# Gated cross-attention, two layers with experts on 8 cores: attention scores from four row groups of TensorE on masked queries, in place of queries restacked through DRAM

## The chip, the cores and the metric

The program runs on the 8 NeuronCores of one Trainium2 chip. The cores share nothing: each gets 128 sequences of 64 tokens by 128 features, rolled so that its own 1,024 tokens come last, does the first layer's attention for all 8,192 tokens, and keeps the rest of the work to its own tokens. Time is device time of the slowest core, in microseconds (us). TensorE, VectorE, ScalarE and GpSimd stand in the rows as PE (PEld for its weight loads), DVE, ACT and POOL; SP is the queue that issues most DMAs. Every engine takes its instructions in the order in which they are written, and waits where a semaphore has not reached its count.

## What is computed

Only the first attention matters here; two expert layers and a second attention follow it and stay as they are.

```
x  = x + tanh(g_xattn[0]) * attention(layernorm(x), ctx, ctx)      # 16 heads of 8 features
q  = (queries @ Wq + bq).reshape(N, L, H, D);  k, v likewise from ctx
sm = einsum('nlhd,nshd->nlhs', q, k) / sqrt(D);  sm = softmax(sm, axis=1)   # over the queries l
attn = einsum('nlhs,nshd->nlhd', sm, v).reshape(N, L, H*D) @ Wo + bo
x  = x + tanh(g_ffn[0]) * experts_0(layernorm(x));  x = x + tanh(g_xattn[1]) * delays_1(...);  x = x + ... experts_1(...)
```

Products of float32 values are made from float16 halves (a high part and what it leaves over): high x high, low x high and high x low.

## The kernel before, in words

**Groups and tiles.** `attention` works through 16 groups of 512 tokens (8 sequences), each of 4 tiles of 128 tokens (2 sequences): 64 tiles n, with t = n mod 4. Each engine has a `body(i, t, n)`, called for i = -4 to 17 and t = 0 to 3; the order of the `if`s in it is the order of the engine's work. Within it, a group is prepared two groups ahead (`has(i + 2)`), and a tile passes through the engines over several calls.

**A group's preparation.** ScalarE and GpSimd split x and ctx into halves (`x_high`, `x_low`, `c_high`, `c_low`). TensorE centres x (`centre`), sums squares (`variance`), makes keys (`k_proj`), queries (`q_proj`) and values (`v_proj`). VectorE scales the queries (`q_scale`), and `q_high`, `k_high` (ScalarE), `q_low`, `k_low` (VectorE) split them into halves in the tile `qk16`, features on partitions.

**The restacking.** A score is a sum over 8 features of one head. The kernel stacks three variants (query high with key high, low with high, high with low) on 96 partitions: SP stores `qk16` to DRAM (`qk_scratch`, two DMAs a group), waits for them, and loads `QM` in 12 DMAs of 8 partitions each (`stack`, L180 and L189): for each of 4 sets of four heads the queries of one head stand on that head's 8 rows only, beside zeros written once at the start (a memset, L508). ScalarE's queue loads `KS` in 3 DMAs (`stack_keys`, L398).

**A tile.** `score(n)` (L267) makes 8 matmuls of 96 rows, 64 keys and 256 (head, query) columns into one of two score buffers of two PSUM banks each; two at a time go to different halves of the columns of the array. `peaks` (VectorE, L530) takes maxima over the queries, `shift` (TensorE, L277) subtracts them, `exps` (ScalarE, L404) makes exponentials, `halves` (GpSimd, L469) and `sums` (VectorE, L536) add them up, `inverse` (L542) inverts, `scale_v` (GpSimd, L478) scales the values by that, `pv` (TensorE, L293) multiplies them with the exponentials, `o_high` and `o_low` (L414, L548) split the result, `x1` (TensorE, L305 to L312) projects it and adds x, and `see` (L552) and `logits` read that. `score(n + 2)` needs the buffer that `exps(n)` has read; `x1(n)` needs `o_low(n)`. GpSimd splits weights of the second layer as well (`WFL`, L490, groups 1 to 9).

**What sets the order around the change.** The hand-written bodies, the two score buffers, and for each group the chain `q_low`, store to DRAM, 12 loads, first `score`.

Of the kernel before, what the change touches and what calls it, by code (L numbers as in the profile page):

```python
# [17 lines left out]
TG = 512  # L18
# [34 lines left out]
x_loaded0 x_loaded1 ctx_loaded0 ctx_loaded1 zeroed q_done k_done v_done v_out qk_stored stacked0 stacked1  # L53
# [32 lines left out]
def has(j):  # L86

    return 0 <= j < G
# [8 lines left out]
def attention(nc, sem, P, W, xg, cg, X, SC, STATS, WR, WH, WL, WFH, WFL, ins, scratch):  # L97


    with ExitStack() as ctx:  # L100
# [27 lines left out]
        qk_stored, stacked = sem("qk_stored"), [sem("stacked0"), sem("stacked1")]  # L128
# [10 lines left out]
        STACK = 16 * (NVAR * HQ + NVAR)  # L139
# [22 lines left out]
        def _(sp):  # L162
# [12 lines left out]
            def stack(j):  # L175
                p = j % 2
                need(sp, stacked[p], STACK * (j // 2))
                for c, low in ((1, k_lo), (0, q_lo)):
                    sp.wait_ge(low, j + 1)
                    nc.sync.dma_start(scratch[p, c].rearrange("h w t -> w h t"), qk16[:, c]).then_inc(qk_stored, 16)  # L180
                sp.wait_ge(qk_stored, 32 * j + 32)
                need(sp, scored, TPG * (j - 1))
                if j == 0:
                    sp.wait_ge(zeroed, 1)
                for var_, half in enumerate((0, 1, 0)):
                    src = scratch[p, 0, half].rearrange("(g h d) t -> h d g t", g=QG, h=HQ)
                    for hh in range(HQ):
                        a = 32 * var_ + DH * hh
                        nc.sync.dma_start(QM[a:a + DH, p, :, hh, :], src[hh]).then_inc(stacked[p], 16)  # L189

            for i in range(-4, G):
# [6 lines left out]
                if has(i + 1):  # L198
                    stack(i + 1)
# [7 lines left out]
        def _(pe):  # L207
# [74 lines left out]
            def pv(n):  # L282
                b = n % 2
                if n == 0:
                    pe.wait_ge(zeroed, 3)
# [36 lines left out]
            def body(i, t, n):  # L322
                if t == 3 and has(i + 2):
                    v_proj(i + 2)
# [1541 lines left out]
```

## Time and profile before

| what | value |
|---|---|
| two runs, us | 557.27 and 554.6, median 555.94 |
| the profiled execution, us | 560.39 |
| its span on the slowest core (core 1), us | 558.7 (the other cores 545.2 to 555.5) |
| TensorE, VectorE, ScalarE, GpSimd busy over the span | 79%, 74%, 62%, 58% |
| attention: first and last score matmuls | 38.3 to 260 us |
| granted TensorE clock, 80 to 240 us | 1.00 |
| DMA, 80 to 240 us | 157 GB/s, 61% of the DMA engines' time |

The profile is of one execution of the slowest core. In the rows further down a row of a timeline gives the start and the duration in us, the engine, the line of the kernel, the operation with its output and inputs, how many instructions were merged (x8), and in brackets how long the engine sat idle just before, and for whom. A row of groups gives after the bar the busy time in all, the mean time of one in ns, and the idle time before them with what ended it. Matmuls are pipelined: one starts long before the one in front has ended, so the spacing of starts is what a matmul costs in a stream.

### The profile page before, as it was taken

To read this page: it belongs to the slowest core of one execution; us is meant where nothing else is said; L and a number is where in the kernel's file an instruction comes from. 1 tells how busy PE (TensorE), PEld (TensorE's weight loads), DVE (VectorE), ACT (ScalarE), POOL (GpSimd) and SP (SyncE) were. 2 spreads that over 40 slices of the span, in tenths; PEclk is the share of its full clock that TensorE was granted. 3 is DMA by queue.
4 is the path that set the end of the run, shared out by engine and by line. 5 is a ranking of instruction groups with operands and counts; after the bars stand their busy time and mean duration, and the time that the engine had idled before them with its cause. 6 is when DMAs were issued, how large, how long until landed. Compare 5 with 4: busy or idle time off the path is not lost. (4 is left out here: it accounts for less than half of the span.)

```text
span 558.7 us, 13600 instructions; the slowest of 8 cores (545.2 to 558.7 us)
## 1 busy us (share of the span) xinstructions
PE 442.8 (79%) x5193; PEld 249.3 (45%) x5193; DVE 415.9 (74%) x824; ACT 344.0 (62%) x631; POOL 325.7 (58%) x317
## 2 busy tenths in 40 slices
PE   1547899999998998988568898899666487589986
PEld 1212455555555554555323343344222255367764
DVE  5725598898888887887479989876992419558876
ACT  3326587787787777754279689889713137144454
POOL 2104588888887668865127567666760018069862
PEclk9977699999999999998689899999867589699999
DMA  4265356656666666330001012105301100199500
GB/s 108 75 161 148 106 147 172 172 157 167 169 156 132 141 170 179 112 98 2 8 16 38 2 44 65 46 6 224 113 0 40 22 0 0 18 201 238 156 19 19
DMA packets 40736, 53.72 MB, mean 96 GB/s; under 512 B 6320, under 2 KB 28704, under 8 KB 40672
## 3 DMA queue, kind: packets, MB, share of 16 engines
q1 hardware_dynamic: 33760, 46.57, 30.4%
q10 hardware_dynamic: 6912, 6.29, 5.3%
q8 instruction: 41, 0.67, 0.5%
q14 instruction: 23, 0.19, 0.1%
HBM read 43.76 MB, written 9.08 MB: 95 GB/s over the span
## 5 line engine op out<-in xcount | busy, mean ns | idle before, releaser
L530 DVE TENSOR_REDUCE mx<-P 128x16 bf16<-128x1024 f32 x64 | 77.6, 1212 | 32.7 <-PE P L267 30.6
L469 POOL TENSOR_TENSOR zh<-ES 128x512 f32<-128x512 f32 x64 | 82.1, 1282 | 14.2 <-ACT ES L404 13.9
L865 POOL TENSOR_TENSOR HL<-HS,HH 128x1024 f16<-128x1024 f32 (+1 forms) x30 | 56.0, 1869 | 30.3 <-ACT HH L827 30.3
L404 ACT ACTIVATE ES<-P 128x1024 f32<-128x1024 f32 x64 | 65.5, 1023 | 13.1 <-PE P L277 11.7
L1490 POOL TENSOR_TENSOR f_ac<-f_au,CB 128x512 f32<-128x512 f32 x32 | 47.2, 1501 | 24.9 <-DMA CB<-c_dram 18.6
L478 POOL TENSOR_TENSOR VV<-v,rz 128x256 f32<-128x256 f32 x64 | 39.7, 621 | 29.6 <-DVE rz L542 27.0
L267 PE MATMUL P<-QM,KS 96*64 96x256 f16 x512 | 43.3, 294 | 16.8 <-DMA QM<-qk_scratch 13.4
L826 ACT ACTIVATE HS<-P,WR 128x512 f32<-128x512 f32 x72 | 51.7, 718 | 0.9 <-PE P L732 0.9
L827 ACT ACTIVATE HH<-P,WR 128x512 f16<-128x512 f32 x72 | 52.1, 724 | 0.0
L414 ACT ACTIVATE OH<-P 128x128 f16<-128x128 f32 x64 | 17.6, 274 | 53.4 <-PE P L293 50.4
L457 POOL TENSOR_TENSOR x<-xg,x 128x512 f16<-128x512 f32 x16 | 18.6, 1161 | 48.8 <-ACT x L351 48.8
L277 PE MATMUL P<-mx,w_minus 128*128 128x512 bf16 x128 | 40.8, 402 | 6.4 <-DVE mx L530 6.1
L1591 DVE TENSOR_TENSOR f_hl<-f_ac,f_hh 128x512 fp32r<-128x512 f32 x32 | 36.1, 1142 | 11.3 <-ACT f_hh L1439 11.3
L293 PE MATMUL P<-ES,VV 128*32 128x64 f32 x2048 | 44.0, 229 | 0.1
L536 DVE TENSOR_REDUCE zz<-zh 128x16 f32<-128x512 f32 x64 | 42.9, 671 | 0.0
L267 PEld LDWEIGHTS P<-QM,KS 96*64 96x64 f16 x512 | 24.4, 114 | 41.4 <-issue 22.3
L1431 ACT ACTIVATE f_silu<-P 128x512 f32<-128x512 f32 x34 | 20.4, 599 | 29.9 <-PE P L1366 28.0
L748 PE MATMUL P<-HH,WH 128*128 128x512 f16 x72 | 29.7, 413 | 10.4 <-DVE HL L957 10.4
L293 PEld LDWEIGHTS P<-ES,VV 128*32 128x32 f32 x2048 | 33.3, 114 | 7.9 <-issue 1.4
L732 PE MATMUL P<-XH,WH 128*128 128x512 f16 x72 | 28.5, 396 | 5.2 <-POOL XL L876 4.3
L931 DVE TENSOR_SCALAR_CACHE_REDUCE cmp_<-SC,trial 128x512 f32<-128x512 f32 x45 | 31.2, 742 | 0.0
L957 DVE TENSOR_TENSOR HL<-HS,HH 128x512 f16<-128x512 f32 (+1 forms) x17 | 25.3, 1489 | 7.4 <-ACT HH L827 7.4
(326 smaller groups left out, 1316.3 us busy)
## 6 DMA issues: line engine op xcount, KB each, us to landing
qk_scratch<-qk SPq DMA_DIRECT2D x32, 256.0 KB, 4.4
CB<-c_dram SPq DMA_DIRECT2D x32, 256.0 KB, 8.0
QM<-qk_scratch SPq DMA_DIRECT2D x192, 32.0 KB
KS<-qk_scratch ACTq DMA_DIRECT2D x48, 128.0 KB
WR<-in_experts SPq DMA_DIRECT2D x9, 514.5 KB, 3.4
xg<-in_xT SPq DMA_DIRECT2D x16, 256.0 KB, 4.9
cg<-in_ctxT SPq DMA_DIRECT2D x16, 256.0 KB, 5.3
WR<-in_experts SPq DMA_DIRECT2D x8, 384.0 KB, 4.0
```

What stands on the lines that cost most here:

```text
L267: last = nc.tensor.matmul(S[n % 2][64 * hh:64 * hh + 64, u, 256 * half:256 * half + 256], KS[:, p, g, c0:c0 + 64], QM[:, p, g, :, c0:c0 + 64],
L277: last = nc.tensor.matmul(S[n % 2][:, u, :].rearrange("p (h l) -> p h l", l=L), W["minus"][:], mx[:, n % 2, HB * u:HB * u + HB].unsqueeze( ...
L293: last = nc.tensor.matmul(BO[b][32 * jq:32 * jq + 32, L * u:L * u + L], VV[:, b, u, jq, hg:hg + 2].rearrange("p g e d -> p (g e d)"), ES[: ...
L404: nc.scalar.activation(ES[:, n % ERING], s, ACT.Exp, scale=DH ** -0.5 / WSCALE ** 2).then_inc(exped, 1)
L469: nc.gpsimd.tensor_tensor(zh[:, n % ZRING], e[:, :, 0:L // 2], e[:, :, L // 2:L], ALU.add).then_inc(halved, 1)
L478: nc.gpsimd.tensor_tensor(VV[:, b, :, :, 0:3:2].rearrange("p u q g e d -> p (u q) g (e d)"), v32[:, j % VRING, 2 * t:2 * t + 2].rearrange( ...
L530: nc.vector.tensor_reduce(mx[:, n % 2], S[n % 2].rearrange("p u (h l) -> p (u h) l", l=L), AX.X, ALU.max).then_inc(maxed, 1)
L536: nc.vector.tensor_reduce(zz[:, b], zh[:, n % ZRING], AX.X, ALU.add).then_inc(summed, 1)
L826: nc.scalar.activation(HS[:, u, c, :], P[:, c, :], ACT.Gelu_apprx_tanh, bias=bias).then_inc(gelu_done, 1)
L827: nc.scalar.activation(HH[:, u, c, :], P[:, c, :], ACT.Gelu_apprx_tanh, bias=bias).then_inc(act_hi, 1)
L865: nc.gpsimd.tensor_tensor(HL[:, n % 2, hs], HS[:, n % 2, hs], HH[:, n % 2, hs], ALU.subtract).then_inc(low_back, 1)
L1490: nc.gpsimd.tensor_tensor(ac[:, n % RC, :], au[:, n % RA, :], CB[:, m % RB, k % CQ, :], ALU.mult).then_inc(weighted, 1)
```

## The change

The queries and keys no longer pass through DRAM. `k_high` and `k_low` write the keys' halves into `K16`, `q_high` and `q_low` the queries' halves into `q16`, and VectorE multiplies `q16` by a column of zeros and ones for each of the four heads of a row group (`mask_half`): four TENSOR_SCALAR instructions of 128 x 512 float16 for the high half, four for the low, a group. `score` makes 24 matmuls a tile in place of 8: for each of the two sequences, for each of the three products, one matmul in each of the four groups of 32 rows. The two banks of a score buffer hold the row groups 0 and 2, and 1 and 3, where they held the two sequences. The columns of Wv and the rows of Wo are permuted to fit, and one `heads` table is loaded with the constants and copied by VectorE. The memset of `QM` goes. `score` is issued one tile further ahead, and all five bodies are in another order.

```diff
-        qk16 = sb("qk16", [128, 2, 2, TG], F16)
+        q16 = sb("q16", [128, 2, TG], F16)
+        K16 = sb("K16", [128, 2, 2, TG], F16)
-        QM = sb("QM", [96, 2, QG, HQ, TG], F16)
-        KS = sb("KS", [96, 2, QG, TG], F16)
+        QM = sb("QM", [128, 2, 2, HQ, TG], F16)
...
-            def stack(j):
-                ...
-                        nc.sync.dma_start(QM[a:a + DH, p, :, hh, :], src[hh]).then_inc(stacked[p], 16)
...
                 if t == 0:
-                    pe.wait_ge(stacked[p], STACK * (j // 2 + 1))
+                    pe.wait_ge(masked, 2 * HQ * (j + 1))
+                    pe.wait_ge(k_lo, j + 1)
                 need(pe, exped, n - 1)
-                for u in range(2):
-                    c0 = 128 * t + 64 * u
-                    for half in range(2):
-                        for hh in range(2):
-                            g = 2 * hh + half
-                            last = nc.tensor.matmul(S[n % 2][64 * hh:64 * hh + 64, u, 256 * half:256 * half + 256],
-                                                    KS[:, p, g, c0:c0 + 64], QM[:, p, g, :, c0:c0 + 64],
-                                                    start=(half == 0), stop=True, skip_group_check=True)
+                for turn in range(2):
+                    for m, (kh, qh) in enumerate(((0, 0), (0, 1), (1, 0))):
+                        for g in range(QG):
+                            u, hh, half = turn, g // 2, g % 2
+                            rows, c0 = slice(32 * g, 32 * g + 32), 128 * t + 64 * u
+                            last = nc.tensor.matmul(S[n % 2][64 * hh:64 * hh + 64, half, 256 * u:256 * u + 256],
+                                                    K16[rows, p, kh, c0:c0 + 64], QM[rows, p, qh, :, c0:c0 + 64],
+                                                    start=(turn == 0 and m == 0), stop=True, skip_group_check=True)
...
-            def stack_keys(j):
-                ...
-                    nc.scalar.dma_start(KS[32 * var_:32 * var_ + 32, p, :, :], src).then_inc(stacked[p], 16)
...
-            nc.vector.memset(QM[:].rearrange("p a b c d -> p (a b c d)").bitcast(I32), 0).then_inc(zeroed, 1)
...
+            def mask_half(j, half):
+                need(dve, scored, TPG * (j - 1))
+                for h in range(HQ):
+                    nc.vector.tensor_scalar(QM[:, j % 2, half, h, :], q16[:, half], W["heads"][:, h:h + 1], None,
+                                            ALU.mult).then_inc(masked, 1)
+            def mask_high(j):
+                dve.wait_ge(q_hi, j + 1)
+                mask_half(j, 0)
+            def mask_low(j):
+                dve.wait_ge(q_lo, j + 1)
+                mask_half(j, 1)
...
             def body(i, t, n):
+                if t == 2 and has(i + 1):
+                    mask_low(i + 1)
                 if t == 3 and has(i + 2):
                     k_low(i + 2)
...
+                if t == 3 and has(i + 2):
+                    q_low(i + 2)
                 if t == 2 and has(i + 2):
                     q_scale(i + 2)
+                if t == 3 and has(i + 2):
+                    mask_high(i + 2)
```

VectorE at the end of a group before (`q_scale`, `k_low`, `see`, `q_low`, then the tile's sums, result, inverse and maxima):

```order
L516 TENSOR_TENSOR sq<-P,sq 128x512 [waits rstd,q_done]
L525 SCALAR_TENSOR_TENSOR qk16<-P,w_bk,qk16 128x512 [waits k_hi]
L552 BN_STATS STATS<-P 128x6 [waits x1_done]
L520 SCALAR_TENSOR_TENSOR qk16<-sq,w_bq,qk16 128x512 [waits q_hi]
L536 TENSOR_REDUCE zz<-zh 128x16 [waits halved]
L548 TENSOR_TENSOR OL<-P,OH 128x128 [waits o_hi]
L542 RECIPROCAL rz<-zz 128x16 [waits v_scaled,summed]
L530 TENSOR_REDUCE mx<-P 128x16 [waits scored]
```

and the same place now:

```order
L487 TENSOR_TENSOR sq<-P,sq 128x512 [waits rstd,q_done]
L496 SCALAR_TENSOR_TENSOR K16<-P,w_bk,K16 128x512 [waits k_hi]
L537 BN_STATS STATS<-P 128x6 [waits x1_done]
L521 TENSOR_REDUCE zz<-zh 128x16 [waits halved]
L533 TENSOR_TENSOR OL<-P,OH 128x128 [waits o_hi]
L527 RECIPROCAL rz<-zz 128x16 [waits v_scaled,summed]
L515 TENSOR_REDUCE mx<-P 128x16 [waits scored]
L491 SCALAR_TENSOR_TENSOR q16<-sq,w_bq,q16 128x512 [waits q_hi]
L502 TENSOR_SCALAR QM<-q16,w_heads 128x512 [waits scored,q_hi]
L502 TENSOR_SCALAR QM<-q16,w_heads 128x512 x3
```

`q_low` moved behind the maxima, and the four masks of the high half stand between those maxima and the next tile's `see`; the four of the low half stand two tiles later (t = 2), likewise in front of that tile's `see`.

GpSimd around the end of the same group now (x halves, scaled values, halves of the exponentials, ctx halves):

```order
L429 TENSOR_TENSOR x16<-xg,x16 128x512 [waits x_hi]
L450 TENSOR_TENSOR VV<-v32,rz 128x2x8x16 [waits pv_done,inverted,v_out]
L441 TENSOR_TENSOR zh<-ES 128x512 [waits summed,exped]
L434 TENSOR_TENSOR c16<-cg,c16 128x512 [waits c_hi]
```

Before, the ctx halves (L462) stood two tiles later in the cycle, at t = 0; now they follow the second `halves` behind the x halves.

## Rows read from the trace of the kernel before

**Rows 1.** Busy time by engine, 80 to 240 us: busy us and instructions, granted clock, DMA.
```profile
80.00:240.00 160.00, 147.41 (x3178) 89.18 (x3176) 136.38 (x267) 123.57 (x251) 128.53 (x126) 1.00 0.61 157
```
**Rows 2.** Groups of instructions, 80 to 240 us.
```profile
L267 PE MATMUL P<-QM,KS 96*64 96x256 f16 x368 | 28.9, 278 | 7.4 <-DMA QM<-qk_scratch 7.4
L277 PE MATMUL P<-mx,w_minus 128*128 128x512 bf16 x92 | 27.8, 384 | 2.9 <-DVE mx L530 2.8
...
L548 DVE TENSOR_TENSOR OL<-P,OH 128x128 f16<-128x128 f32 x46 | 13.0, 283 | 8.6 <-ACT OH L414 8.6
...
L462 POOL TENSOR_TENSOR c<-cg,c 128x512 f16<-128x512 f32 x12 | 13.9, 1158 | 0.0
L490 POOL TENSOR_TENSOR WFL<-WR,WFH 128x768 fp32r<-128x768 f32 x7 | 12.7, 1819 | 0.0
```
**Rows 3.** Timeline of TensorE: first score of groups 3, 14 and 15.
```profile
86.88 0.63 PE L267 MATMUL P<-QM,KS 96*64 96x256 f16 x8 [0.30 <-DMA QM<-qk_scratch]
...
238.27 0.28 PE L267 MATMUL P<-QM,KS 96*64 96x256 f16 x1
...
249.92 1.07 PE L267 MATMUL P<-QM,KS 96*64 96x256 f16 x8 [1.62 <-DMA QM<-qk_scratch]
```
**Rows 4.** Timeline of TensorE: one tile, and the next tile's score.
```profile
183.37 0.63 PE L267 MATMUL P<-QM,KS 96*64 96x256 f16 x8 [1.06 <-DMA QM<-qk_scratch]
183.93 0.23 PE L305 MATMUL P<-w_xi,x 128*128 128x136 f16 x1
...
185.32 0.60 PE L277 MATMUL P<-mx,w_minus 128*128 128x512 bf16 x2 [0.26 <-DVE mx L530]
```
**Rows 5.** VectorE instructions on SBUF by group: TENSOR_SCALAR of 1,024, 512 and 128 elements.
```profile
L1210 DVE TENSOR_SCALAR X<-X,w_bvo 128x1024 f32<-128x1024 f32 x1 | 0.7, 731 | 0.0
...
L978 DVE TENSOR_SCALAR cmp_<-SC,thr 128x512 f32<-128x512 f32 x1 | 0.5, 486 | 0.0
...
L1555 DVE TENSOR_SCALAR r_score<-r_exp 128x128 f32<-128x128 f32 x2 | 0.4, 224 | 2.2 <-ACT r_exp L1424 2.2
```
**Rows 6.** Timeline of VectorE and GpSimd, both at work on SBUF.
```profile
305.45 2.00 POOL L858 TENSOR_TENSOR WL<-WR,WH 128x1024 f16<-128x1024 f32 x1 [0.54 <-ACT WH L812]
...
306.96 0.77 DVE L1013 TENSOR_SCALAR YS<-YS,w_gf 128x512 f32<-128x512 f32 x1
...
387.71 2.48 DVE L1016 TENSOR_TENSOR YS<-YS,cmp_ 128x512 f32<-128x512 f32 x1
...
389.60 1.72 POOL L872 TENSOR_TENSOR X<-X,YS 128x512 f32<-128x512 f32 x1
...
390.12 1.76 DVE L1016 TENSOR_TENSOR YS<-YS,cmp_ 128x512 f32<-128x512 f32 x1
```
**Rows 7.** Timeline of VectorE and GpSimd at the end of a group.
```profile
87.15 1.16 POOL L457 TENSOR_TENSOR x<-xg,x 128x512 f16<-128x512 f32 x1 [1.32 <-ACT x L351]
87.55 1.22 DVE L530 TENSOR_REDUCE mx<-P 128x16 bf16<-128x1024 f32 x1 [0.22 <-PE P L267]
88.27 0.62 POOL L478 TENSOR_TENSOR VV<-v,rz 128x256 f32<-128x256 f32 x1
88.85 1.28 POOL L469 TENSOR_TENSOR zh<-ES 128x512 f32<-128x512 f32 x1
```
**Rows 8.** Timeline of the start: VectorE's zeros, first query scaling, q_low, last query matmul, first score.
```profile
11.73 6.88 DVE L508 MEMSET QM<- 96x8192 int32 x1 [2.06 <-issue]
...
18.97 0.63 PE L213 MATMUL P<-x,w_w16h 128*128 128x512 f16 x1
...
22.80 0.68 DVE L516 TENSOR_TENSOR sq<-P,sq 128x512 f32<-128x512 f32 x1
...
24.28 0.75 DVE L520 SCALAR_TENSOR_TENSOR qk<-sq,w_bq,qk 128x512 f16<-128x512 f32 x1
...
30.24 0.38 PE L213 MATMUL P<-x,w_w16h 128*128 128x512 f16 x1
...
38.33 1.06 PE L267 MATMUL P<-QM,KS 96*64 96x256 f16 x8 [4.44 <-DMA QM<-qk_scratch]
```

More of the change, by code:

```diff
@@ L94, in own, with attention @@
     return 0 <= j < GO
-def attention(nc, sem, P, W, xg, cg, X, SC, STATS, WR, WH, WL, WFH, WFL, ins, scratch):
+def attention(nc, sem, P, W, xg, cg, X, SC, STATS, WR, WH, WL, WFH, WFL, ins):
     with ExitStack() as ctx:
@@ L322, in body @@
             def body(i, t, n):
-                if t == 3 and has(i + 2):
-                    v_proj(i + 2)
-                if tile(n + 1):
-                    score(n + 1)
-                if t == 1 and has(i + 2):
-                    variance(i + 2)
                 if t == 0 and has(i + 2):
@@ L332, in body @@
                     k_proj(i + 2)
+                if t == 1 and has(i + 2):
+                    variance(i + 2)
+                if t == 3 and has(i + 2):
+                    v_proj(i + 2)
                 if t == 2 and has(i + 2):
                     q_proj(i + 2)
+                if tile(n - 3):
+                    pv(n - 3)
                 if tile(n - 4):
                     x1(n - 4)
-                if tile(n - 3):
-                    pv(n - 3)
+                if tile(n + 2):
+                    score(n + 2)
                 if tile(n + 1):
@@ L476, in scale_v @@
                 if n == 0:
[L477 to L478 removed]
+                    pool.wait_ge(zeroed, 2)
+                nc.gpsimd.tensor_tensor(VV[:, b, :, :, 0:3:2].rearrange("p u q g e d -> p g (u q) (e d)"),
                                         v32[:, j % VRING, 2 * t:2 * t + 2].rearrange(
[L480 to L482 removed]
+                                            "p b (q g) e d -> p g (b q) (e d)", g=2),
+                                        rz[:, b].rearrange("p (g q) -> p g q", g=2).unsqueeze(3).to_broadcast(
+                                            [128, 2, HB, 2 * DH]), ALU.mult).then_inc(v_scaled, 1)
             def body(i, t, n):
+                if tile(n - 1):
+                    scale_v(n - 1)
+                if tile(n + 1):
+                    halves(n + 1)
+                if t == 1 and has(i + 3):
+                    x_low(i + 3)
                 if t == 2 and has(i + 3):
[L486 removed]
+                    c_low(i + 3)
                 k = i - 1
[L488 removed]
+                if t == 0 and 0 <= k < len(chunks):
                     pool.wait_ge(wf_hi, k + 1)
@@ L492, in body @@
                 q = i - FIRST - 2
-                if t == 1 and 0 <= q < 2:
+                if t == 0 and 0 <= q < 2:
                     pool.wait_ge(w_hi, q + 1)
@@ L496, in body @@
                                             ALU.subtract).then_inc(w_lo, 1)
-                if tile(n - 1):
-                    scale_v(n - 1)
-                if t == 0 and has(i + 2):
-                    c_low(i + 2)
-                if tile(n + 1):
-                    halves(n + 1)
             steps(body)
@@ L564, in body @@
                     see(n - 5)
-                if t == 3 and has(i + 2):
-                    q_low(i + 2)
                 if tile(n - 2):
@@ L574, in body @@
                     peaks(n + 1)
+                if t == 3 and has(i + 2):
+                    q_low(i + 2)
                 if t == 2 and has(i + 2):
                     q_scale(i + 2)
+                if t == 3 and has(i + 2):
+                    mask_high(i + 2)
                 if t == 1 and i == 1:
```

121 lines of the change are left out of this document (47 added, 74 removed).

## The prediction, made before the changed kernel ran

> **What bounds the kernel now.** I read the busy table over the middle of the attention first, then the groups with their idle time, then the timeline of one tile, then the places where two engines touch SBUF together. From the first score of group 3 to that of group 14 the program takes 238.27 - 86.88 = 151.4 us for 11 groups, 13.76 us a group [rows 3]. Over 80 to 240 us TensorE is busy 147.41 of 160 us at the full granted clock, VectorE 136.38, GpSimd 128.53, ScalarE 123.57 [rows 1]; for a group of 13.76 us that is 12.68, 11.73, 11.05 and 10.63 us. So TensorE leads, and VectorE is less than a microsecond behind it. TensorE's idle time in front of the scores is a wait for the DMAs that load `QM`, 7.4 us in this stretch, 0.64 us a group; for the maxima it waits 2.9 us [rows 2]. VectorE's longest idle time there is 8.6 us, for ScalarE's OH and so for TensorE behind it [rows 2]. The reader is to see that the DMA path costs only those 0.64 us a group once the pipeline runs. It costs more at the start, where the first score waits for it until 38.33 [rows 8].
>
> **What goes.** The DMA waits go: 0.64 us a group at most, 4.44 us in front of the first score [rows 8], 1.62 us in front of the last group, with a score at half speed behind it (1.07 us, where 0.63 is usual [rows 3, 4]). The 6.88 us memset of `QM` goes from the start of VectorE's queue. The queue of SP loses 14 of its DMAs a group and ScalarE's 3; nobody waits there for anything else, as ScalarE has 3 us to spare a group [rows 1], so I put that at nothing.
>
> **TensorE, the scores.** Eight matmuls, two at a time, take 183.93 - 183.37 = 0.56 us until the next work starts, 0.070 us each [rows 4]. Now there are 24. No row shows matmuls in different groups of rows. If four stream together, each costs half, and a tile's scores take 24 x 0.035 = 0.84 us; if still only two, 24 x 0.070 = 1.68 us. I take 0.84, since the pairs of today reach their halves of the array in the same way. That is +0.28 us a tile and +1.12 a group: 12.68 + 1.12 = 13.80 us, as long as the whole group takes today. So even with no wait left TensorE has nothing to win in the steady part.
>
> The Trainium skill, "TensorE: Matmul & The Clock Gate", section "Packing small matmuls — row/col tiling", gives 3.07 times for four row tiles of 32 rows. By that, worked from today's 0.14 us for one alone, the scores would take an estimated 24 x 0.14 / 3.07 = 1.09 us a tile, and TensorE 14.8 us a group, still under the VectorE sum below. No run here shows it yet.
>
> **VectorE, the masks.** Eight TENSOR_SCALAR of 128 x 512 float16 a group are added. In float32 such an instruction takes 731 ns for 1,024 elements, 486 for 512, 224 for 128 [rows 5]: 245 ns for 512 elements and the same again as a fixed part. If 16-bit elements go twice as fast, one mask takes 0.36 us, and back to back about 0.07 less, as one instruction starts 0.07 us before the one in front has ended (390.12 against 387.71 + 2.48 [rows 6]): 0.29. The ends are 0.15 (the row of 128 elements) and 0.66 (the row of 1,024, if 16-bit elements went at half the float32 speed). I take 0.29, next to the row of the same element count: 8 x 0.29 = 2.32 us, and 11.73 + 2.32 = 14.05 us a group. VectorE becomes the longest queue. The four in front of `see` also stand in front of the result (`o_low`) that TensorE's `x1` waits for, and of the next maxima.
>
> **VectorE against GpSimd.** This is the term that decides. An instruction of VectorE on SBUF does not run beside one of GpSimd: the TENSOR_SCALAR at 306.96 ended at 307.73, 0.28 us behind the GpSimd instruction that ran from 305.45 to 307.45, where it takes 0.486 alone [rows 5, 6]. And two VectorE instructions do not stay together: GpSimd's L872 asked at 389.60, while VectorE was in its first L1016; it got in when that ended (390.19) and held the second until 391.32, 1.13 us [rows 6]. So each mask can lose about 1.1 us to one GpSimd instruction that stands ready; it gets 0.2 back, as its fixed part passes in the wait. GpSimd is busy 80% of the time [rows 1]. What is ready when the masks come? Behind the last maxima of a group (87.55 to 88.77) GpSimd has `halves` to run (88.85, 1.28 us) [rows 7], and in the new order the ctx halves (1.16 us, L462 [rows 2]) follow. I count two instructions between the masks of the high half: 2 x (1.1 - 0.2) = 1.8 us. The masks of the low half meet the rest of a `halves`: half of it, 0.6 - 0.2 = 0.4 us. In 7 of the 12 steady groups a weight split (1.82 us [rows 2]) stands behind that; I count it half the time: 1.6 x 7/12 / 2 = 0.5 us. Together 2.7 us, and 14.05 + 2.7 = 16.75 us a group. The ends: nothing, if the masks come where GpSimd idles; and 5.6 us, if the x halves, the scaled values, both `halves`, the ctx halves and the weight split all get in.
>
> **The sum.** Steady part, groups 2 to 13: 12 x (16.75 - 13.76) = +36 us. Start: without the memset the first `q_scale` no longer starts at 22.80 but when the queries are there (18.97 + 0.63 = 19.6), 3.2 us earlier; `q_low` ends at 25.03 - 3.2 = 21.8 [rows 8]; eight masks and two GpSimd instructions (2.3 + 1.8) end at 26. In TensorE's queue the first score now stands behind the next group's queries (30.24 + 0.38 - 3.2 = 27.4). With the half-speed matmuls of this stretch I put it at 29 in place of 38.33: -9 us. End: the last two groups lose the 1.62 us wait and the slow score behind it: -2 us. Together +25 us on the profiled execution's 560.4, that is 585. That execution was 0.8% above the median of the runs, 555.9, so against the median I predict **581 us**.
>
> **Rivals.**
>
> The masks escape GpSimd. It idles 2.7 us a group, over 1 us of it just in front of the x halves [rows 1, 7]. Then TensorE sets the pace at 13.80: 12 x 0.04 - 9 - 2 = -10.5, 545 us, not slower; at VectorE's 14.05, 548. The point is the lock wait: under 0.65 us a group the time falls under today's, as 12 x (14.05 + 0.65 - 13.76) = 11. For it speaks that a delayed VectorE also delays GpSimd, whose scaled values wait for it; against it that `halves` and the ctx halves are ready just then.
>
> The row groups do not stream four at a time. Then the scores take 1.68 us and TensorE 12.68 + 4 x 1.12 = 17.2 us a group; with some of VectorE's waits in series I put it at 17.8: 12 x 4.0 - 11 = +37, 593 us. For it: no row shows four together. Against it: the pairs do stream.
>
> The Trainium skill, "TensorEngine Tiling (Array Packing)", "Gotcha 1: PSUM Pressure", says that different row tiles cannot access one PSUM bank at the same time. Here row groups 0 and 2 write one bank, on different partitions, and 1 and 3 the other; if the rule holds whatever the partitions, this rival is what follows. No row bears on it.
>
> TensorE's clock falls. If VectorE sets 16.75 us a group, TensorE idles about 3 us, mostly in one piece behind the masks. After an idle 1.62 us the score at 249.92 ran at about half speed, 1.07 against 0.63 us [rows 3, 4], the lower of the two levels of 1.2 and 2.4 GHz. If that happens in each group and some 1.2 us of it (a score of 0.84 and the result behind it, half as fast) lies on the path: +14 us, 595 us. Against it: waits of 1.06 us left the clock full [rows 1, 4].
>
> That the change does not do what it says (16-bit masks at 0.66 us, no lock) would give 11.73 + 5.3 = 17.0 us a group and about 584; the masks' durations tell it from the forecast.
>
> **Chances.** Forecast 0.45 (its own range 564 to 600), masks escape 0.30, row groups 0.13, clock 0.09, something between 0.03. About 2% (11 us) is what a measurement of this kernel can tell from no change. Faster by over 2% (under 545): just over half of the second case, 0.17. Within 2%: the rest of it, a short lock wait in the first, and the last, 0.21. Slower by over 2% (over 567): 0.62. Range: from 540, which leaves out a corner of the escape case with a better start, to 603, past which lie only several costs at once.
>
> **What would show it.** In the profile after: a group of 16 to 17.5 us between first scores; VectorE busy over 90% there; masks with a wide spread, some near 0.3 us and some over 1 us, the long ones ending just behind a GpSimd instruction; TensorE idle in front of `x1` and `shift` for VectorE; the first score near 29 us; a tile's scores taking 0.84 us. Masks all near 0.3 us would show the forecast wrong, and scores near 1.7 us the second rival right.

## The result, and the profile after

The changed kernel takes **601.4 us** (median of 11 runs) against 556.95 for the kernel before beside it (10 runs): a ratio of **1.079**, 95% interval 1.076 to 1.082. It is slower, as forecast, and inside the range of 540 to 603; but the forecast was 581, and the loss of 44.5 us is 1.8 times the 25 us that were forecast. The profiled execution took 601.99 us. One run of each kernel (609.73 and 579.89 us) fell into a slower state, in which the cores of a die show a lower granted clock; ratios, here and below, leave such runs out.

The head of its page, and under it the busy times of 80 to 240 us (columns as in [rows 1]):

```profile
span 600.3 us, 15488 instructions; the slowest of 8 cores (585.2 to 600.3 us)
...
PE 470.0 (78%) x6217; PEld 271.5 (45%) x6217; DVE 488.1 (81%) x952; ACT 349.6 (58%) x631; POOL 332.7 (55%) x317
```

```profile
80.00:240.00 160.00, 133.93 (x2978) 83.81 (x2976) 149.67 (x277) 98.51 (x193) 101.86 (x98) 0.89 0.19 59
```

The lead has changed hands: VectorE is busy 149.67 of 160 us, TensorE 133.93, and TensorE's granted clock is down to 0.89 in the mean. The DMA engines' share fell from 0.61 to 0.19, and nobody waits for `QM`'s DMAs any more.

Where the time went is read from the scores in TensorE's timeline (L249 now): the first of all, the first of group 3, of group 14, and the last.

```profile
29.35 1.02 PE L249 MATMUL P<-QM,K 32*64 32x256 f16 x24
...
82.53 0.85 PE L249 MATMUL P<-QM,K 32*64 32x256 f16 x24
...
280.72 0.85 PE L249 MATMUL P<-QM,K 32*64 32x256 f16 x24
...
301.74 0.85 PE L249 MATMUL P<-QM,K 32*64 32x256 f16 x24
```

The start is 38.33 - 29.35 = 9.0 us earlier [rows 8]. From there to group 3 the change loses 53.2 - 48.6 = 4.6 us, and over the 11 groups from 3 to 14 it takes 198.2 us in place of 151.4 [rows 3]: **18.02 us a group instead of 13.76**, +46.8. The sum is -9.0 + 4.6 + 46.8 = +42.4 at group 14, and the span is 41.6 us longer. The last two groups are as long as before.

One group in four stretches, each from one tile's scores to the next (same columns):

```profile
145.91:150.71 4.80, 4.80 (x68) 2.57 (x67) 3.83 (x10) 2.82 (x6) 3.29 (x4) 0.66 0.02 3
150.71:154.39 3.68, 3.68 (x73) 2.15 (x71) 3.28 (x7) 2.85 (x8) 3.68 (x4) 1.00 0.20 42
154.39:157.93 3.54, 3.54 (x131) 2.67 (x129) 3.54 (x8) 2.84 (x6) 0.63 (x2) 1.00 0.65 225
157.93:163.94 6.01, 3.32 (x71) 2.04 (x69) 6.01 (x9) 3.04 (x7) 4.58 (x6) 0.91 0.01 1
```

The fourth stretch is the long one: VectorE works through all of its 6.01 us and TensorE only 3.32. In the first the granted clock is 0.66, TensorE is busy throughout, and VectorE waits about 1 us for it. The timeline of that fourth stretch, VectorE and GpSimd together, then ScalarE and TensorE behind them (the third and the fourth mask come from views of shorter windows):

```profile
157.44 1.24 POOL L429 TENSOR_TENSOR x<-xg,x 128x512 f16<-128x512 f32 x1 [2.91 <-ACT x L333]
157.58 4.30 DVE L502 TENSOR_SCALAR QM<-q,w_heads 128x512 f16<-128x512 f16 x4
158.64 0.67 POOL L450 TENSOR_TENSOR VV<-v,rz 128x256 f32<-128x256 f32 x1
159.26 1.30 POOL L441 TENSOR_TENSOR zh<-ES 128x512 f32<-128x512 f32 x1
160.53 1.20 POOL L434 TENSOR_TENSOR c<-cg,c 128x512 f16<-128x512 f32 x1
161.80 0.28 DVE L537 BATCH_NORM_STATS2 STATS<-P 128x6 f32<-128x128 f32 x1
162.11 0.19 ACT L382 ACTIVATE SC<-P 128x8 f32<-128x8 f32 x1 [2.84 <-DVE STATS L537]
162.19 1.02 ACT L378 ACTIVATE ES<-P 128x1024 f32<-128x1024 f32 x1
162.44 0.74 PE L275 MATMUL P<-ES,VV 128*32 128x64 f32 x32 [2.69 <-ACT SC L382]
```

```profile
159.37 1.34 DVE L502 TENSOR_SCALAR QM<-q,w_heads 128x512 f16<-128x512 f16 x1
...
160.64 1.24 DVE L502 TENSOR_SCALAR QM<-q,w_heads 128x512 f16<-128x512 f16 x1
```

The four masks of the high half meet **four** GpSimd instructions: x halves (`x_low`, L429), scaled values (L450), `halves` (L441) and ctx halves (`c_low`, L434). These end at 158.68, 159.31, 160.56 and 161.73; the third mask ends at 160.71 and the fourth at 161.88, each 0.15 us behind a GpSimd instruction. The two engines take turns, one instruction each, though all four masks stand ready in VectorE's queue. The low half's masks ran undisturbed a stretch earlier:

```profile
148.62 1.12 DVE L502 TENSOR_SCALAR QM<-q,w_heads 128x512 f16<-128x512 f16 x4
150.82 0.30 DVE L537 BATCH_NORM_STATS2 STATS<-P 128x6 f32<-128x128 f32 x1 [1.08 <-PE P L294]
```

Four masks cost 1.12 us alone and 4.30 among GpSimd's: 3.18 us a group of waiting. Of the ten high sets that start between 85 and 260 us, nine take 4.29 or 4.30 us and one 3.39; of the ten low sets seven take 1.12 or 1.13 and three, which meet `halves` or a weight split, 2.15, 3.74 and 2.15. Behind the high set `see` (L537) starts late, so ScalarE's `logits` (L382), so `exps` behind `logits` in ScalarE's queue, so TensorE's `pv`, which stands idle 2.69 us. In the list of waits of 80 to 240 us (engine, line, what it waited for, us in all, times, longest):

```profile
ACT SC L382 <- DVE STATS L537: 33.7, 19, 3.4
PE P L275 <- ACT SC L382: 25.5, 10, 3.3
```

After that pause TensorE works at the lower clock for a while: the score at 163.94 takes about 1.49 us where 0.85 is usual. This in turn is what VectorE waits for, 1.08 us, at 150.82.

### The profile page after: what moved, and what is told of

Same layout as the page of the kernel before. It is cut to its first block and busy times, and to the rows that moved or that the text cites. A ratio compares the mean times of both kernels' runs of the same rounds, so it can differ in the third digit from the quotient of the medians.

```text
span 600.3 us, 15488 instructions; the slowest of 8 cores (585.2 to 600.3 us)
## 1 busy us (share of the span) xinstructions
PE 470.0 (78%) x6217; PEld 271.5 (45%) x6217; DVE 488.1 (81%) x952; ACT 349.6 (58%) x631; POOL 332.7 (55%) x317
## 5 line engine op out<-in xcount | busy, mean ns | idle before, releaser
L441 POOL TENSOR_TENSOR zh<-ES 128x512 f32<-128x512 f32 x64 | 83.2, 1300 | 26.2 <-ACT ES L378 25.9
L502 DVE TENSOR_SCALAR QM<-q,w_heads 128x512 f16<-128x512 f16 x128 | 86.5, 737 | 0.0
L515 DVE TENSOR_REDUCE mx<-P 128x16 bf16<-128x1024 f32 x64 | 74.9, 1171 | 3.0 <-PE P L249 3.0
L275 PEld LDWEIGHTS P<-ES,VV 128*32 128x32 f32 x2048 | 34.6, 115 | 70.3 <-issue 63.7
L450 POOL TENSOR_TENSOR VV<-v,rz 128x256 f32<-128x256 f32 x64 | 41.5, 649 | 42.7 <-DVE zz L521 29.3
L249 PE MATMUL P<-QM,K 32*64 32x256 f16 x1536 | 63.6, 304 | 0.9 <-ACT ES L378 0.7
L429 POOL TENSOR_TENSOR x<-xg,x 128x512 f16<-128x512 f32 x16 | 20.0, 1252 | 59.4 <-ACT x L333 59.4
L382 ACT ACTIVATE SC<-P 128x8 f32<-128x8 f32 x64 | 11.8, 184 | 63.7 <-DVE STATS L537 62.3
L249 PEld LDWEIGHTS P<-QM,K 32*64 32x64 f16 x1536 | 41.8, 117 | 14.0 <-ACT ES L378 3.6
L259 PE MATMUL P<-mx,w_minus 128*128 128x512 bf16 x128 | 44.0, 430 | 1.9 <-DVE mx L515 1.9
L521 DVE TENSOR_REDUCE zz<-zh 128x16 f32<-128x512 f32 x64 | 42.6, 666 | 0.0
```

Of the source, the lines that this page charges most:

```text
L249: last = nc.tensor.matmul(S[n % 2][64 * hh:64 * hh + 64, half, 256 * u:256 * u + 256], K16[rows, p, kh, c0:c0 + 64], QM[rows, p, qh, :, c0 ...
L259: last = nc.tensor.matmul(S[n % 2][:, u, :].rearrange("p (h l) -> p h l", l=L), W["minus"][:], mx[:, n % 2, HB * u:HB * u + HB].unsqueeze( ...
L275: last = nc.tensor.matmul(BO[b][32 * jq:32 * jq + 32, L * u:L * u + L], VV[:, b, u, jq, hg:hg + 2].rearrange("p g e d -> p (g e d)"), ES[: ...
L441: nc.gpsimd.tensor_tensor(zh[:, n % ZRING], e[:, :, 0:L // 2], e[:, :, L // 2:L], ALU.add).then_inc(halved, 1)
L502: nc.vector.tensor_scalar(QM[:, j % 2, half, h, :], q16[:, half], W["heads"][:, h:h + 1], None, ALU.mult).then_inc(masked, 1)
L515: nc.vector.tensor_reduce(mx[:, n % 2], S[n % 2].rearrange("p u (h l) -> p (u h) l", l=L), AX.X, ALU.max).then_inc(maxed, 1)
```

## The experiments

The theory after the comparison: a mask loses time because VectorE and GpSimd take turns on SBUF, an instruction at a time, so what is lost goes by the number of instructions that meet. Its rivals: VectorE's queue is just longer; TensorE's clock is the price; SBUF is shared by the amount that each engine moves; the scores' new shape costs. All were timed beside the kernel before on the same chip (its medians there 556.4 to 558.8). "DVE busy" is of 160 us (80 to 240), in the profiled run of each.

| run | what is altered in the changed kernel | median us | ratio to before, 95% | DVE busy |
|---|---|---|---|---|
| (the change) | 8 masks of 512 | 601.4 | 1.079 (1.076 to 1.082) | 149.7 |
| e1_masks_early | high masks earlier in VectorE's order | 584.0 | 1.050 (1.045 to 1.056) | 156.9 |
| e2_fill_no_read | 8 memsets for the masks | 540.9 | 0.973 (0.966 to 0.979) | 154.3 |
| e3_keep_clock | 10 more matmuls a group | 601.8 | 1.084 (1.077 to 1.091) | 160.0 |
| e4_ctx_halves_back | `c_low` back to its old place | 600.4 | 1.080 (1.074 to 1.086) | 159.1 |
| f1_stack_dma | no masks, 16 DMAs a group | 597.1 | 1.069 (1.062 to 1.075) | 109.6 |
| f2_high_on_act | 4 masks on ScalarE, 4 on VectorE | 572.2 | 1.024 (1.018 to 1.030) | 156.9 |
| f3_one_mask_per_half | 2 masks of 2,048 | 542.5 | 0.971 (0.965 to 0.976) | 155.9 |
| g2_four_of_both_halves | 4 masks of 1,024 | 575.1 | 1.028 (1.022 to 1.034) | 158.6 |
| g3_sixteen_of_a_quarter | 16 masks of 256 | 627.5 | 1.123 (1.117 to 1.130) | 158.0 |
| g1_and_per_half | 2 ANDs of 1,024 words | 551.1 | 0.987 (0.982 to 0.992) | 159.9 |
| g1b_times_per_half | 2 products of 2,048 | 550.6 | 0.984 (0.978 to 0.990) | 159.9 |
| h1_high_dma_low_times | 16 DMAs and 1 product of 2,048 | 557.8 | 1.001 (0.997 to 1.005) | 138.9 |

### The first four: place, lock, clock, one neighbour

**Place.** The high masks move ahead of `see`, behind `k_low`.

```diff
                 if t == 3 and has(i + 2):
                     k_low(i + 2)
+                if t == 3 and has(i + 2):
+                    mask_high(i + 2)
...
-                if t == 3 and has(i + 2):
-                    mask_high(i + 2)
```

> The changed kernel with one move in VectorE's order: the four masks of the high half right behind k_low, ahead of that tile's see, sums and maxima, where GpSimd sat idle 2.91 us for the x halves (the low half stays where it is). Same instructions, same number. Theory A (VectorE and GpSimd take turns on SBUF, and the four masks each wait for one GpSimd instruction): the set takes 4 x 0.28 = 1.1 us in place of 4.3, a group falls from 18.1 to about 14.3 us, the time from 601 to 550-562. Rival B (eight more instructions in VectorE's queue are the cost, wherever they stand): 590 or more.

Measured: 584.0, between the two expectations and so a miss of both: better than the change, worse than hoped for. The high set did not escape: at its new place it takes 4.17 us (the one at 137.38), among `halves`, the scaled values, `halves` and a weight split, while the low set stays at 1.14. The masks average 693 ns instead of 791, but `q_low` (L491), which takes about 740 ns alone, now takes 1,487. The turns were partly passed on to another instruction:

```profile
L502 DVE TENSOR_SCALAR QM<-q,w_heads 128x512 f16<-128x512 f16 x76 | 48.0, 693 | 1.2
...
L491 DVE SCALAR_TENSOR_TENSOR q<-sq,w_bq,q 128x512 f16<-128x512 f32 x10 | 14.9, 1487 | 0.0
```

**The lock alone.** Each mask becomes a memset of the same 128 x 512 float16 (as 256 words), so that the queue and every wait stay and the operand in SBUF goes; the queries are then constants, and the output is not the reference's.

```diff
-                    nc.vector.tensor_scalar(QM[:, j % 2, half, h, :], q16[:, half], W["heads"][:, h:h + 1], None,
-                                            ALU.mult).then_inc(masked, 1)
+                    nc.vector.memset(QM[:, j % 2, half, h, :].bitcast(I32), 872428544).then_inc(masked, 1)
```

> The changed kernel with each of the 128 masks replaced by a memset of the same tile as 256 32-bit words (the scores are then of constant queries; the output is not the reference's). Same place and number, no tensor read from SBUF. Theory A: the four behind the maxima stay near 0.25-0.3 us each, about 1.1 us a set in place of 4.3; a group of about 14.3 us, time 550-562. Rival B: the queue is as long and in the same order: 590 or more.

Measured: 540.9, 60 us less than the change and below the 550 to 562 of its expectation. The summary of the tile's instructions (ns: least, median, most) shows 88 memsets all of one length:

```profile
L502 DVE MEMSET QM<- x88: 272/272/272, 86.6 to 229.0; 128x256 int32 x88
```

A memset alone takes 272 ns and a mask alone 328 (at least) to 350 (median over the whole attention), so the queue is nearly as long (8 x 0.06 to 0.08 us, about 0.5 us a group less), VectorE is busy 154.3 us, and still nothing is lost: the extra queue isn't the price, the turns are. The 24 matmuls a tile are those of the change, so the new shape of the scores isn't the price either. The Trainium skill, "SBUF — State Buffer", section "Who interferes with whom", says that a VectorE instruction with at most one input in SBUF, outside the modes that use two ports, does not contend with GpSimd, that `tensor_scalar` is among those that can enter such a mode, and that in one whoever issues first holds the shared pair of ports for the whole instruction while the other engine is blocked. The memsets' 272 ns without exception, and the masks' 328 to 1,904, agree with it.

**The clock.** Ten matmuls of 128 x 512 a group in front of `centre`, so that TensorE does not stand idle in one piece.

```diff
+                for _ in range(FILL if j > 2 else 0):      # FILL = 10
+                    nc.tensor.matmul(BQ, W["centre16"][:], xh, start=True, stop=True)
```

> The changed kernel with ten more 128x512 float16 matmuls in front of each centring (group 3 on), into the bank that the centring overwrites, in the stretch in which TensorE waits 2.7 us for the masks. If the half clock behind that wait lies on the path (about 1.2 us a group), the score of the first tile behind it takes 0.85 in place of 1.49 us and the time falls by 10-16 us to 585-591. If the clock only fills slack: 599-603. If the extra matmuls themselves delay the tile: slower than 601.

Measured: 601.8, with this row for 80 to 240 us:

```profile
80.00:240.00 160.00, 139.78 (x3059) 85.42 (x3056) 160.00 (x277) 96.98 (x194) 103.41 (x97) 1.00 0.17 53
```

The clock was kept at 1.00, and the time did not move, as expected of a clock that only fills slack. VectorE is now busy all of the 160 us: the 1.2 us a group that it had waited for a slow TensorE came back as more turns (masks 880 ns in the mean, `q_low` 1,478; the low set, 1.12 us before, takes 3.57 at 145.88 among `halves` and a weight split). So the fall of the clock is real, but it is not what makes the group long: without it a group still takes 18.1 us, (276.52 - 77.41) / 11 between the first scores of groups 3 and 14.

**One neighbour fewer.** `c_low`, the last of the four GpSimd instructions among the high masks, goes back to the place that it had in the kernel before.

```diff
+                if t == 0 and has(i + 2):
+                    c_low(i + 2)
...
-                if t == 2 and has(i + 3):
-                    c_low(i + 3)
```

> The changed kernel with GpSimd's ctx halves back at their place of before (t = 0, between the scaled values and the halves of the exponentials), so that three GpSimd instructions stand ready at the high masks in place of four. Theory A: one turn of 1.1 us less a group, 16 x 1.1 = 15-18 us less, 583-587, and the set of masks takes about 3.2 us in place of 4.3. Rival B: 600-603.

Measured: 600.4, a miss: no gain, and a time that its rival B allows, though the memsets speak against that rival. The high set did lose turns, two of its four where one was expected; but the low set gained three, as the ctx halves, `halves` and a weight split now stand ready there:

```profile
137.72 2.49 DVE L502 TENSOR_SCALAR QM<-q,w_heads 128x512 f16<-128x512 f16 x4
...
144.59 4.39 DVE L502 TENSOR_SCALAR QM<-q,w_heads 128x512 f16<-128x512 f16 x4
```

```profile
144.30 1.16 POOL L434 TENSOR_TENSOR c<-cg,c 128x512 f16<-128x512 f32 x1
145.41 1.34 POOL L441 TENSOR_TENSOR zh<-ES 128x512 f32<-128x512 f32 x1
146.71 1.86 POOL L468 TENSOR_TENSOR WFL<-WR,WFH 128x768 fp32r<-128x768 f32 x1
```

The masks average 864 ns, `q_low` 1,398. A count of what stands ready in one timeline does not price an edit: with one neighbour gone, others met.

### The number of instructions

Three kernels change the number of masks a group and leave the elements as they are. Two of 2,048 (one column of heads for all four, so its output is not the reference's), four of 1,024, sixteen of 256 (the lines are cut short in the second and third):

```diff
-                for h in range(HQ):
-                    nc.vector.tensor_scalar(QM[:, j % 2, half, h, :], q16[:, half], W["heads"][:, h:h + 1], None,
-                                            ALU.mult).then_inc(masked, 1)
+                nc.vector.tensor_scalar(QM[:, j % 2, half], q16[:, half].unsqueeze(1).to_broadcast([128, HQ, TG]),
+                                        W["heads"][:, 0:1], None, ALU.mult).then_inc(masked, 1)
```

```diff
-                    nc.vector.tensor_scalar(QM[:, j % 2, half, h, :], q16[:, half], ...   # four, in mask_high and mask_low
+                    nc.vector.tensor_scalar(QM[:, j % 2, :, h, :], q16[:], ...            # four in all, at mask_low's place
```

```diff
+                    for c in (slice(0, TG // 2), slice(TG // 2, TG)):
-                    nc.vector.tensor_scalar(QM[:, j % 2, half, h, :], q16[:, half], ...
+                        nc.vector.tensor_scalar(QM[:, j % 2, half, h, c], q16[:, half, c], ...
```

> One TENSOR_SCALAR of 2,048 elements for each half in place of four of 512, with the same column of heads for all four heads (so the masks, and the output, are not the reference's). As many elements are written and read. Turns by the instruction: at most one GpSimd instruction gets in ahead of each set instead of four, VectorE's sum 11.73 + 2 x 1.1 + 1.2 to 2.4 = 15.1 to 16.3 us at most, and GpSimd waits longer: 550 to 580 us, ratio 0.99 to 1.045. Rival (a share of SBUF by elements moved while both engines want it): as many microseconds as with eight, 595 to 605 us.

> Four masks a group, each over both halves (1,024 elements), all at the place of the low ones; as many elements as eight. Turns by the instruction: four instructions can lose at most four turns of 0.9 to 1.1, between the 542 of two instructions and the 601 of eight: 555 to 580 us, ratio 1.0 to 1.04. Rival (time goes by the elements, or it is the place of the high masks alone that costs): by elements 595 to 605; by the place alone, the low place having been undisturbed, 545 to 550.

> Sixteen masks a group of 256 elements each, at the places of the eight. Turns by the instruction, as long as GpSimd has instructions ready (some 11 a group, of which about 5 get in now): two to four more get in, plus 8 x 0.1 us of fixed part: 18.1 + 2 to 5 us a group, 620 to 660 us, ratio 1.11 to 1.19. Rival (by elements, or GpSimd already gets in all it has): 600 to 612.

Measured: 542.5, 575.1, (601.4) and 627.5 for 2, 4, 8 and 16. The summaries of 80 to 240 us, of two, four and sixteen:

```profile
L501 DVE TENSOR_SCALAR QM<-q,w_heads x23: 740/850/1799, 79.3 to 228.9; 128x2048 f16<-128x2048 f16 x23
```

```profile
L503 DVE TENSOR_SCALAR QM<-q,w_heads x40: 470/845/2337, 84.0 to 229.1; 128x1024 f16<-128x1024 f16 x40
```

```profile
L503 DVE TENSOR_SCALAR QM<-q,w_heads 128x256 f16<-128x256 f16 x131 | 66.5, 577 | 0.0
```

Each kernel writes 4,096 elements a partition a group and reads as many, and the time rises by 26 to 33 us with each doubling of the instructions. A share by amount would leave it alone. Part of the rise is the instructions' own time, since each has a fixed part: at their least (740, 470, 328 and 273 ns) the 2, 4, 8 and 16 of a group take 1.5, 1.9, 2.6 and 4.4 us. The rest is turns: the means of 80 to 240 us (1,230, 1,134, 791 and 577 ns) are above the least by 1.0, 2.7, 3.7 and 4.9 us a group, and `q_low` loses some 0.7 us more with four and with sixteen. From two masks to eight the turns are most of the rise; from eight to sixteen the masks' own time counts about as much. For the masks, then, **the loss goes by the number of instructions, not by what they move**. The runs with four and with sixteen met their expectations. The one with two came out 7.5 us below the 550 to 580 of its own: its turns took 1.0 us a group, where up to 2.2 were allowed for.

### Other engines and queues

**Half of the masks on ScalarE.**

```diff
+            def mask_high(j):                                    # in ScalarE's body, at t == 1
+                act.wait_ge(q_hi, j + 1)
+                need(act, scored, TPG * (j - 1))
+                for h in range(HQ):
+                    nc.scalar.activation(QM[:, j % 2, 0, h, :], q16[:, 0], ACT.Copy,
+                                         scale=W["heads"][:, h:h + 1]).then_inc(masked_act, 1)
```

> The four masks of the high half run on ScalarE (Copy with the head's column as scale), the four of the low half stay on VectorE. Lock theory: VectorE loses the set that met four GpSimd instructions; its sum is 11.73 + 4 x 0.29 + the turns of the low set (0 to 1.8), 13 to 14.7 us a group, ScalarE's 10.6 + 4 x 0.5 = 12.6 to 13; 545 to 572 us, ratio 0.98 to 1.03, masks on VectorE below 500 ns in the mean. Rival (a longer queue, whatever the engine: TensorE waits for whoever makes QM): 585 to 600.

Measured: 572.2, at the upper end of the expectation, against the queue rival's 585 to 600. One part missed: the four masks left on VectorE were to average below 500 ns and take 983, and `q_low` 1,495; with the high set gone, the low set met four GpSimd instructions (4.17 us for the one at 131.75), and `q_low` met them too. ScalarE's four take 719 each and don't vary.

**No masks: copies in SBUF by DMA.**

```diff
+            def stack(j):                                        # on SP's queue
+                sp.wait_ge(q_lo, j + 1)
+                need(sp, scored, TPG * (j - 1))
+                for g in range(QG):
+                    for h in range(HQ):
+                        rows = slice(32 * g + DH * h, 32 * g + DH * h + DH)
+                        nc.sync.dma_start(QM[rows, p, :, h, :], q16[rows]).then_inc(stacked[p], 16)
```

> No masks on VectorE: 16 DMAs a group on SyncE's queue copy each head's rows of q16 straight into QM (SBUF to SBUF), QM being zeroed once at the start; scores from four row groups and all else as in the change. Lock theory (what costs is that VectorE's masks take turns with GpSimd on SBUF): without them VectorE falls back to some 12 us a group, TensorE sets 13.3 to 13.8, and the start keeps most of its 9 us: 541 to 550 us, ratio 0.972 to 0.99. Rival (the change's new shape of the scores, or of the pipeline, is itself what makes a group long): stays over 580. Third way: the copies land late, the first scores of a group wait for them, 556 or more, seen as TensorE idle in front of the scores for the DMAs.

Measured: 597.1, a miss, by the third way of its expectation. VectorE is at 109.6 of 160 us, so no turns are to blame. The queue of SP (its issues merged) and the waits of 80 to 240 us:

```profile
139.41 11.65 SPq L184 DMA_DIRECT2D QM<-q  x16
...
155.95 12.87 SPq L184 DMA_DIRECT2D QM<-q  x16
```

```profile
ACT q L371 <- DMA QM<-q: 22.4, 10, 3.6
...
PE P L263 <- DMA QM<-q: 20.6, 10, 3.4
```

Sixteen issues take 11.65 us, 0.73 each in this row and 0.69 in the median, and the next high half of the queries (`q_high`, L371) may not overwrite the source before the last has landed. `q_low`, 16 issues, landing, `q_high`, `q_low` close a loop of 155.95 - 139.41 = 16.5 us a group.

### A version that keeps the scores and drops the turns

One instruction for each half, with every head's rows right, needs a second operand: a table made once at the start, as a product in float16 or as an AND on 32-bit words.

```diff
-                for h in range(HQ):
-                    nc.vector.tensor_scalar(QM[:, j % 2, half, h, :], q16[:, half], W["heads"][:, h:h + 1], None,
-                                            ALU.mult).then_inc(masked, 1)
+                nc.vector.tensor_tensor(QM[:, j % 2, half], q16[:, half].unsqueeze(1).to_broadcast([128, HQ, TG]),
+                                        rows_of[:], ALU.mult).then_inc(masked, 1)
```

> As the run with AND, but as a product in float16, 2,048 elements from two operands. If two 16-bit operands go at the rate of the masks: about 0.9 to 1.2 us each, 542 to 552 us. If they go at the rate of 32-bit elements, 2.1 us each: VectorE 11.73 + 4.2 + turns of 1 to 2 = 17 to 18 us a group, 585 to 600.

> The masks as two TENSOR_TENSOR a group, one for each half: the queries, read once for each head, AND a table of ones and zeros, as 1,024 32-bit words; the table is made at the start. Every head's rows are right. Turns by the instruction: as with one TENSOR_SCALAR per half (542 us), plus the longer instruction, 1.2 us in place of 0.85, so 0.7 us a group on VectorE, which is about full there: 542 to 556 us, ratio 0.97 to 0.995. Rival (time goes by the elements read, here twice as many): 570 or more.

Measured: 550.6 (0.984, 0.978 to 0.990) and 551.1 (0.987, 0.982 to 0.992), both within their expectations: **50 us faster than the change**, and 1.6% and 1.3% below the kernel before. The intervals leave out 1, but neither gain is clear of the 2% that counts as a change here. The product's instructions in 80 to 240 us:

```profile
L508 DVE TENSOR_TENSOR QM<-q,rows_of x23: 1215/1390/2286, 81.8 to 238.9; 128x2048 f16<-128x2048 f16 x23
```

At its least it takes 1,215 ns, the AND 1,217, where TENSOR_SCALAR on as many elements took 740. As 1,024 elements more cost TENSOR_SCALAR 270 ns (470 to 740), about 200 ns of either are a fixed part, and two 16-bit operands go at about half the rate of one. VectorE is full (159.9 of 160 us), with 2 x 0.48 us a group more to do: that is the 8 us between this version and the 542.5 of f3.

The last run takes one of the two products away: the high half by 16 DMAs a group ahead, the low half by the product.

> The high half of the masked queries by 16 DMAs a group from the queries in SBUF, issued as soon as that half is there, a group ahead; the low half by one product in float16 on VectorE, as in the run with products. VectorE loses one of its two long instructions, 1.75 us a group in the mean, of a queue that was full; TensorE then sets some 13.3 us a group: 541 to 547 us, ratio 0.968 to 0.982. Rival: the issues, 0.4 to 0.7 us each, and their landing take longer than ScalarE's next high half can wait, a loop of 14 us or more: 550 or more, with ScalarE idle in front of that half for the DMAs.

Measured: 557.8, a miss, at a time that its rival gives. VectorE has room again (138.9), but the 16 issues take 10.99 us. At the start ScalarE waits 5.88 us for the copies in front of the second `q_high` (L374), and the first score starts at 33.34 us, not at 27.85 as with two products:

```profile
147.55 10.99 SPq L186 DMA_DIRECT2D QM<-q  x16
```

```profile
33.34 1.50 PE L266 MATMUL P<-QM,K 32*64 32x256 f16 x24 [6.25 <-issue]
...
33.34 0.72 ACT L374 ACTIVATE q<-sq,w_bq 128x512 f16<-128x512 f32 x1 [5.88 <-DMA QM<-q]
```

Later nothing is won back: from the first score of group 2 to that of group 14 a group takes 14.3 us (63.02 to 234.60), as with two products (56.18 to 228.21), where 13.3 was expected. In 80 to 240 us ScalarE waits only 0.6 us for the copies, so the rival's loop shows at the start alone, and what makes those groups long stays open.

## Why the prediction was right in direction and short in size

- **TensorE, the scores: right.** Predicted 0.84 us a tile; measured 155.17 - 154.39 = 0.78 to the start of the next work. The four row groups do stream together:

```profile
154.39 0.85 PE L249 MATMUL P<-QM,K 32*64 32x256 f16 x24
155.17 0.60 PE L259 MATMUL P<-mx,w_minus 128*128 128x512 bf16 x2
```

  The 0.14 us that the prediction takes for one alone is twice the spacing of pairs and no row of a single one: the rows that follow set 128x512 matmuls 0.22 us apart at the full clock, so 256 columns take an estimated 0.11. Against that the gain is 24 x 0.11 / 0.78 = 3.4 times, near the 3.07 quoted from the Trainium skill, "TensorE: Matmul & The Clock Gate", section "Packing small matmuls — row/col tiling".

```profile
151.93 0.38 PE L192 MATMUL P<-c,w_w16h 128*128 128x512 f16 x1
152.15 0.38 PE L193 MATMUL P<-c,w_w16l 128*128 128x512 f16 x1
```

  Two at a time would need 24 x 0.11 / 2 = 1.3 us, so more than two stream together. The rule of the Trainium skill, "TensorEngine Tiling (Array Packing)", "Gotcha 1: PSUM Pressure", does not bind here: row groups 0 and 2 write one bank, on different partitions, and stream. The second rival (1.68 us a tile) is out.
- **VectorE, the masks: right.** 0.29 us each back to back was predicted; 1.12 / 4 = 0.28 measured.
- **VectorE against GpSimd: right in kind, the term that failed in size and make-up.** "I count two instructions between the masks of the high half" gave 1.8 us; four got in, 3.18 us. The 0.4 for the low half and the 0.5 for the weight split did not occur in the group shown; in the mean of the ten low sets they come to 0.47 together. The sum for VectorE, 16.75 us a group, came out at 149.67 / 160 x 18.02 = 16.86, and that is luck: the masks with their turns fill 52.6 / 160 x 18.02 = 5.9 us where 2.32 + 2.7 = 5.0 was reckoned, and the rest of the queue 10.9 in place of 11.73.

```profile
L502 DVE TENSOR_SCALAR QM<-q,w_heads 128x512 f16<-128x512 f16 x72 | 52.6, 791 | 0.0
```

  The sentence "An instruction of VectorE on SBUF does not run beside one of GpSimd" is too wide. `sums` (L521), with one input in SBUF, takes 658 to 670 ns in all 35 cases of 80 to 240 us, beside a weight split too:

```profile
150.84 1.82 POOL L468 TENSOR_TENSOR WFL<-WR,WFH 128x768 fp32r<-128x768 f32 x1
151.03 0.67 DVE L521 TENSOR_REDUCE zz<-zh 128x16 f32<-128x512 f32 x1
```

- **The step that failed: VectorE's sum was taken as the group's length.** Groups 2 to 13 were to cost +36 us; by the first scores of groups 2 and 14 they cost (280.72 - 62.69) - (238.27 - 73.27) = +53.0, and a group is longer than the 16 to 17.5 us that were to show the forecast.

```profile
73.27 0.28 PE L267 MATMUL P<-QM,KS 96*64 96x256 f16 x1
```

```profile
62.69 0.85 PE L249 MATMUL P<-QM,K 32*64 32x256 f16 x24
```

  The sum took VectorE as never idle. In fact it idles 18.02 - 16.86 = 1.16 us a group, behind a TensorE that its own lateness had slowed. Over twelve groups that is 14 us of the 17 that are missing. The run that removed the idle time says more: with the clock kept (e3) VectorE never idles and the group is as long, because 880 - 350 = 530 ns a mask and 740 ns on `q_low`, 5.0 us a group by this estimate, then go into turns. So the lock's term was mis-sized: about 5.0 with VectorE full, where 2.7 was taken and 5.6 was the upper end.
- **The clock rival: the fall came, its price did not.** The trace shows 0.66 in one stretch of each group, behind the 2.69 us pause. But e3 kept the clock and gained nothing; 595 us would have been near the right size for a wrong reason.
- **Who waits.** The prediction had TensorE idle in front of `x1` for `o_low` and in front of `shift`. It is `pv` that waits, through `see` and `logits`: the masks stand in front of `see`, ScalarE's queue has `logits` in front of `exps`, and `pv` has both behind it.
- **Start and end.** The first score was put at 29 and came at 29.35. By group 2 the gain is 73.27 - 62.69 = 10.6. The 2 us at the end did not come: from the first score of group 14 to the last of all it is 21.0 us after and 21.3 before.
- **The escape rival** (545 to 548, 0.30) describes well what happens without turns or with few: 540.9 with memsets, 542.5 with two masks. For the kernel as changed it was wrong.

What stays open: what decides, once VectorE is full, which of its instructions meets which of GpSimd's. The timelines of e1, e3, e4 and f2 show where the turns went when they were taken away in one place (to the high set at its new place, to the low set, to `q_low`, with `halves` and a weight split among those met), but none of these was foretold. A mask in a form of one operand that does not contend at all was not tried.

## What to carry to other kernels

Where VectorE and GpSimd both work on SBUF, count the instructions of the busier engine that take turns, not their elements: eight short ones can each let a whole GpSimd instruction in, and the same work in two longer ones cost 50 us less here, even at half the rate per element. When an engine comes to be full, a wait taken away in one place (an earlier slot, a kept clock, one neighbour less) tends to come back in another, so price the engine's whole queue, its own idle time behind slowed partners included. And before a computed copy is handed to DMAs, price the issues: sixteen of 0.7 us made a loop that was longer than the group.

## What the runs showed of the hardware

- VectorE's masks and GpSimd's instructions alternate one by one even when VectorE has the next one ready: four masks back to back took 1.12 us alone and 4.30 among four GpSimd instructions. Memsets of VectorE took no part in it (272 ns, all 88), nor did `sums`, a TENSOR_REDUCE with one input in SBUF (658 to 670 ns, all 35).
- Matmuls of 32 rows in four row groups, with two groups on one bank of PSUM, ran at 0.78 us for 24 of 256 columns at the full clock.
- A pause of 2.69 us of TensorE was followed by work at the lower of its clocks (0.66 granted in the mean of a stretch of 4.80 us behind it), and with ten more matmuls a group in its place the granted clock stayed at 1.00; the time did not change.
- An issue of a DMA between two places in SBUF, 8 partitions of 2 x 1 KB, took 0.69 us of SP's queue in the median, and 0.62 with half as much.
